# Two small softmaxes of a Perceiver layer: exponentials moved from ScalarE to GpSimd

## The edit

The two Exp of ScalarE are replaced by `tensor_tensor` with the operation `pow` on GpSimd, whose first operand is a tile filled with e. The row sums, which ScalarE accumulated along with Exp, become reductions on VectorE, and VectorE subtracts the row maximum of the gate's logits ahead of the power. All semaphores keep their meaning. The diff, cut to its core:

```diff
@@ setup
+EULER = 2.718281828459045
...
+        euler = sb("euler", [P, K])
@@ GpSimd
             pool.iota(iota[:, :], pattern=[[1, E]], base=0, channel_multiplier=0,
                       allow_small_or_imprecise_dtypes=True).then_inc(consts_ready, 1)
+            pool.memset(euler[:, :], EULER).then_inc(pool_step, 1)
+            pool.wait_ge(pool_step, 6)
+
+            pool.wait_ge(sin2_ready, 1)
+            pool.tensor_tensor(mixw[:, :], euler[:, :], mixw[:, :], ALU.pow).then_inc(mix_exp, 1)
+            pool.wait_ge(gate_ready, 1)
+            pool.tensor_tensor(gl[:, :], euler[:, 0:E], gl[:, :], ALU.pow).then_inc(gate_exp, 1)
@@ ScalarE
             act.activation(ang[:, :], ang[:, :], ACT.Sin, scale=0.5).then_inc(sin_ready, 1)
-            act.wait_ge(sin2_ready, 1)
-
-
-            act.activation(mixw[:, :], mixw[:, :], ACT.Exp, accum_out=row_sum[:, 0:1]).then_inc(mix_exp, 1)
             deviation(3)
-            act.wait_ge(gate_ready, 1)
-            act.activation(gl[:, :], gate_ps, ACT.Exp, bias=gneg[:, 0:1], accum_out=gsum[:, 0:1])\
-               .then_inc(gate_exp, 1)
@@ VectorE
             dve.wait_ge(mix_exp, 1)
+            step(dve.tensor_reduce(row_sum[:, :], mixw[:, :], AX_X, ALU.add))
             step(dve.reciprocal(row_inv[:, :], row_sum[:, :]))
...
             dve.wait_ge(gate_raw, 1)
-            dve.tensor_reduce(gneg[:, :], gate_ps, AX_X, ALU.max, negate=True).then_inc(gate_ready, 1)
+            step(dve.tensor_reduce(gneg[:, :], gate_ps, AX_X, ALU.max, negate=True))
+            dve.tensor_scalar(gl[:, :], gate_ps, gneg[:, 0:1], None, ALU.add).then_inc(gate_ready, 1)
             dve.wait_ge(gate_exp, 1)
+            step(dve.tensor_reduce(gsum[:, :], gl[:, :], AX_X, ALU.add))
             step(dve.reciprocal(ginv[:, :], gsum[:, :]))
```

## The computation

```python
def attn(x):                                  # the mixing; x is normalised first
    xh = x.reshape(B, L, H, DK).transpose(0, 2, 1, 3)
    m = xh.mean(axis=(0, 1))
    angle = jnp.clip(m @ m.T, -jnp.pi, jnp.pi)
    logits = jnp.sin(angle * 0.5) ** 2
    attn = softmax(logits)                    # 64 x 64
    return einsum('ij,bhjd->bhid', attn, xh)

def ffn(x):                                   # x is normalised first
    w = softmax(xf @ Wg + bg)                 # the gate, 8 wide
    top_w, top_idx = top_k(w, 2)
    top_w = top_w / (top_w.sum(-1) + 1e-8)
    cw = zeros.at[rows, top_idx].add(top_w)
    for e in range(8):
        h = gelu(xf @ W1[e] + b1[e])
        out = out + cw[:, e:e + 1] * (h @ W2[e] + b2[e])
    return layernorm(out) * gamma + beta
```

## Baseline

| what | before |
|---|---|
| median of 3 runs | 155.98 us (154.37 to 156.0) |
| span of the profiled execution | 152.0 us |
| TensorE busy | 128.9 us (85%) |
| ScalarE busy | 75.1 us (49%) |
| VectorE busy | 62.4 us (41%) |
| GpSimd busy | 2.1 us (1%), 16 instructions |
| mean granted TensorE clock | 0.959 |

### One profiled run, no edit

The page is one execution under the profiler, slowest core; times in us unless marked ns, Lnnn a source line. Parts: engine busy times, 40 slices in busy tenths (PEclk is TensorE's granted clock), DMA queues, the critical chain, the costliest instruction groups (busy, mean ns, idle before and its releaser), DMA issues.

```text
span 152.0 us, 2574 instructions
## 1 busy us (share of the span) xinstructions
PE 128.9 (85%) x877; PEld 103.3 (68%) x877; DVE 62.4 (41%) x224; ACT 75.1 (49%) x235; POOL 2.1 (1%) x16
## 2 busy tenths in 40 slices
PE   0468999999699996999922599999999999999980
PEld 0336677449564595555911299799999999999960
DVE  1356856764848738486484452210100101010114
ACT  0368664841749325583386664334434434434450
POOL 5000000000000000000000000000000000000000
PEclk9999999999999999999997559999999999999997
DMA  4899999999999960000000000000000000000000
GB/s 122 249 405 379 436 422 435 433 420 418 422 440 440 418 272 4 0 0 0 0 0 0 4 0 0 0 0 4 0 2 0 0 4 0 0 0 0 4 0 35
DMA packets 4441, 21.93 MB, mean 144 GB/s; under 512 B 457, under 2 KB 2769, under 8 KB 3409
## 3 DMA queue, kind: packets, MB, share of 16 engines
q1 hardware_dynamic: 4432, 21.82, 35.8%
HBM read 21.69 MB, written 0.13 MB: 144 GB/s over the span
## 4 chain that ended last, share of the span: by engine, by line
PE 75%; DVE 8%; ACT 7%; DMA 5%; issue 2%; SPq 1%; DVEq 0%; ACTq 0%
PE scores_ps L655 20%; PE gates_ps L665 18%; PE bank L560 8%; PE scores_ps L543 8%; DMA ctx_n<-in_ctx 5%; PE gates_ps L508 4%; PE scores_ps L551 3%; PE gates_ps L591 3%; PE bank L517 2%; ACT ctx_n L367 2%; PE bank L591 2%; PE bank L508 2%; ACT nn L420 1%; DVE ctx_t L722 1%; DVE st L696 1%
## 5 line engine op out<-in xcount | busy, mean ns | idle before, releaser
L655 PEld LDWEIGHTS scores_ps<-ctx_t,w1w 128*128 128x128 f32 x256 | 39.5, 199 | 3.4 <-issue 0.3
L655 PE MATMUL scores_ps<-ctx_t,w1w 128*128 128x128 f32 x256 | 40.0, 283 | 0.0
L445 ACT ACTIVATE ctx_t<-scores_ps,colv 128x128 f32<-128x128 f32 x64 | 23.4, 367 | 32.1 <-PE scores_ps L655 32.1
L665 PE MATMUL gates_ps<-w1w,ctx_t 128*128 128x256 f32 x128 | 37.7, 380 | 0.0
L921 DVE SCALAR_TENSOR_TENSOR ctx_t<-gates_ps,ctx_t 128x256 f32<-128x256 f32 x8 | 3.9, 484 | 45.7 <-PE gates_ps L665 45.7
L665 PEld LDWEIGHTS gates_ps<-w1w,ctx_t 128*128 128x128 f32 x128 | 19.6, 191 | 0.2
L406 ACT ACTIVATE attn<-scores_ps,neg_max 128x64 f32<-128x64 f32 x48 | 14.4, 312 | 5.6 <-DVE neg_max L785 5.2
L560 PE MATMUL bank<-ctx_n,attn 128*64 128x257 f32 x96 | 13.2, 396 | 0.0
L543 PE MATMUL scores_ps<-ctx_t,aw 128*64 128x256 f32 x96 | 12.3, 388 | 0.0
L406 ACT ACTIVATION_READ_ACCUMULATOR attn<-scores_ps,neg_max 128x1 f32 x48 | 9.7, 203 | 0.0
L560 PEld LDWEIGHTS bank<-ctx_n,attn 128*64 128x64 f32 x96 | 5.2, 135 | 5.0 <-DVE attn L792 4.5
(11 more groups left out here) (144 smaller groups left out, 154.8 us busy)
## 6 DMA issues: line engine op xcount, KB each, us to landing
w1w<-in_expert_w SPq DMA_DIRECT2D x8, 2048.0 KB, 29.8
ctx_n<-in_ctx SPq DMA_DIRECT2D x4, 512.0 KB, 8.3
gw<-in_gru_w SPq DMA_DIRECT2D x2, 768.0 KB, 10.0
aw<-in_attn_w SPq DMA_DIRECT2D x1, 512.0 KB, 3.9
rowv<-in_rows SPq DMA_DIRECT2D x1, 260.0 KB, 8.7
aw<-in_attn_w SPq DMA_DIRECT2D x1, 256.0 KB, 7.2
xs<-in_x SPq DMA_DIRECT2D x1, 128.0 KB, 2.1
out<-ctx_t SPq DMA_DIRECT2D x1, 128.0 KB, 1.7
```

Of the source, the lines that this page charges most:

```text
L445: act.activation(h_t[:, n % 4, :], bank[n % 4][:, 0:T], ACT.Gelu, bias=colv[:, B1 + n:B1 + n + 1]).then_inc(gelu_done, 1)
L655: last = pe.matmul(bank[n % 4][:, 0:T], w1w2[:, e, c * FF + f * P:c * FF + (f + 1) * P], xf_t[:, c, :], start=(c == 0), stop=(c == C - 1))
L665: last = pe.matmul(bank[4 + e % 2][:, 0:D], h_t[:, n % 4, :], w1w2[:, e, o:o + D], start=(f == 0), stop=(f == FC - 1))
```

## Expected

The prediction took the serial path from the sine's square to the mixing matmul as setting the end: 2.9 us of power plus 0.3 us of signals instead of 1.54 us, 1.7 us slower, giving 157.7 us, range 154.8 to 164.0.

## Measured

Slower: a run takes 6.2% more time than it did.

| what | after |
|---|---|
| median of 4 runs | 165.2 us (164.78 to 165.44); before, measured beside it, 155.9 us |
| ratio after to before | 1.0623 (95% interval 1.0572 to 1.0674) |
| profiled execution | 164.78 us, span 162.9 us |
| GpSimd busy | 14.4 us, 19 instructions |
| ScalarE busy | 72.1 us |

The account below looks back on a forecast made before the run.

Parts of the forecast that it names:

- Slower, and by this step: Mixing softmax, sine's square to mixing matmul: 3.2 us or more instead of 1.54, 1.7 us slower; slower by over 1% 0.52.
- twenty times an affine select per element: GpSimd's power in the mixing softmax: estimated from the select's 2.3 ns, 64 x 46 ns, about 2.9 us.
- The sum built on it: Mixing softmax step: power of about 2.9 us plus 0.3 us for signals on both sides, 3.2 us or more.
- a power without vector arithmetic: GpSimd's power: if it ran without vector arithmetic, the time would be far above the forecast; no size given.
- The gate's power of 128x8: Gate, on GpSimd: 0.4 us at the same rate, with two VectorE steps of about 0.2 us more, covered by slack.
- nearly 3 us of slack: Gate: its chain ends at 92.10 us, TensorE turns the weights at 95.06, which covers the gate's added time.
- The row sum on VectorE: Mixing softmax: the new row sum runs beside the mixing matmul and costs nothing.
- ScalarE's remaining table loads: ScalarE's loads for root and Gelu: hidden; Gelu's earlier table gains nothing, since TensorE doesn't wait there.
- The way to a faster kernel: Mixing power only three times as slow as a select, 0.45 us: saves about 0.8 us, kernel 155.2 us.

## Afterwards

### Why the prediction was wrong

The cause is shown: the power of 128x64, the exponential of the mixing softmax, takes 10.54 us on GpSimd and stands on the only path from the sine to the mixing matmul. The step from the end of the sine's square to that matmul takes 10.84 us in the place of 1.54, 9.30 us more, and the medians differ by 9.3 us (155.9 to 165.2 us; by the interval of the ratio 8.9 to 10.5). That the two agree to the tenth is partly chance, as the two profiled spans differ by 10.9 us. With the mixing Exp alone put back on ScalarE the kernel took 156.03 us, as before; with a product in the place of the powers, all else as changed, 155.33 us.

- Slower, and by this step: right, though the forecast gave slower by over 1% a chance of 0.52 only. It took the path from the end of the sine's square over the exponential to the mixing matmul, 1.54 us in the trace of before, and let whatever stands there count one to one. With half of the columns in the power, the power and the step both fell by 5.1 us, and the median by 5.0.
- The failed step is the size of one term: the power was set at twenty times an affine select per element, 46 ns, 2.9 us in all. The sum built on it holds; the term doesn't. Powers of 8, 32 and 64 elements a partition measured 1.64, 5.44 and 10.54 us, so 159 ns for each element, about 70 times the select's 2.3 ns. The step was set at 3.2 us and took 10.84; the forecast of 157.7 us lacked 7.5 us, and the upper bound of 164.0 us lay below the measured time. The prediction did say that a power without vector arithmetic would be far above the forecast, but by the same sum its range ended at a power of about 9.3 us. Why an element costs 159 ns no run here shows.
- The factor of twenty had no row to rest on: no instruction that GpSimd ran before was more than a fill, a select or a ramp. Such a term wants a range that is wide on a scale of factors. A factor of 5 to 100 would have given 0.7 to 15 us for the power.
- The gate's power of 128x8 was forecast at 0.4 us, hidden in nearly 3 us of slack before TensorE uses the gate's result. That slack was counted to a matmul; the weight load ahead of it reads the result 0.21 us earlier, so it was 2.75 us. The power took 1.64 us, the gate's chain became 1.79 us longer, and the slack shrank to 1.62 us, by less than the chain grew because TensorE, longer at the half clock, came 0.66 us later itself. With the gate's power alone on GpSimd 1.06 us were left, with half of the columns in the mixing power 0.83. It stayed hidden in all of them: the mechanism held, the size was off by four.
- The row sum on VectorE was forecast as free, beside the mixing matmuls. With its reciprocal it ended at 94.01 us, and VectorE's next instruction, held by the mixing matmul, began at 94.98: right. ScalarE's remaining table loads are hidden too, as forecast: the one for the root (82.62 to 83.90 us) ends during the power, which runs to 93.56, and the one for Gelu ends at 97.77, 2.31 us before the first Gelu.
- The way to a faster kernel, a cheap power with a gain of 0.8 us, needed 0.45 us for 64 elements. A product meets that, at 0.30 us, with the step at 0.60 us instead of 1.54; yet its median of 155.33 us is no gain over the kernel before (ratio 0.9995, 0.9953 to 1.0037). So even that gain of a shorter step isn't shown in the kernel's time.

A rival that fits the first trace is a price of first use, since the long power is also the first. With one more power of the same shape 80 us earlier, both took 10539 ns and the kernel stayed at 165.31 us, so there is none. The Trainium skill, GPSIMD Engine Reference, section Instruction dispatch, tells that the first call of a freshly loaded kernel, a piece of GpSimd code, pays about 6 us; no such price shows in these traces.

Open: 0.7 us of the two spans' difference lie in the expert stage, at 4.6 instead of 3.1 us on the half clock. The idle time of TensorE ahead of the mixing matmul alone doesn't set this: by the mean clock over the stage's first 12 us, it ran 2.9 us at half both after 1.41 us of idle time (a product in the place of the powers) and after 6.55 us (a power of half the columns), 3.1 and 3.6 us after 2.36 us (the kernel before, and the mixing Exp back on ScalarE), and 4.6 us after 11.7 us (both traces with the full power). What does set it stays open.

### What to carry to other kernels

An operation that an engine offers isn't thereby an operation that it does quickly: on GpSimd a product and a power of the same form and shape differed by a factor of 35 (0.297 and 10.542 us). Before an exponential goes to another engine to save a table load of 1.28 us, time that one operation at two sizes away from the path; 64 elements a partition were too many here, and the 8 of the gate were harmless only because of their slack. Taking the table load off the path does shorten the step, to 0.60 us with a product, though no gain of the kernel's time was shown; what the change lacked was an engine with a quick exponential.

### What the runs showed of the hardware

- A `tensor_tensor` power in float32 on GpSimd takes about 0.37 us plus 159 ns for each element a partition (128x8: 1.64, 128x32: 5.44, 128x64: 10.54 us). It was the same for e to the e as for e to the squares of sines, and the same the first time as the second.
- A `tensor_tensor` product there took 205 ns for 128x8 and 297 ns for 128x64: 1.6 ns for each further element. The Trainium skill, GPSIMD Engine Reference, section Elementwise — side-by-side cycle accounting, puts an add of 2048 elements at 4497 ns, by estimate 2.2 ns for each. The product here is of that order, the power with its 159 ns is not.
- From the end of VectorE's square to the start on GpSimd it took 0.15 us with the power and 0.16 with the product, from GpSimd's end to TensorE's matmul 0.15 and 0.14 us.
- From the square to the first expert matmul TensorE was granted half its clock (0.50, 1.2 GHz of 2.4), before as well as after, and the dense expert matmuls ran on at it for some 3.1 us before and 4.6 us after.
